# A graph layer kernel: pairs of chunks share a PSUM bank and a signal, one-hots are made two hands ahead, and two copies are left out

## What was changed

The products of two chunks go into the two halves of one PSUM bank and raise one signal; two banks alternate, as before. SEL holds two hands, and a hand's one-hots are made while the hand two before it is added, with one signal per hand. Loop A transposes XN itself and not a copy (XS); loop B multiplies by QT itself and not by a copy (QS). In loop A both tiles of a pair are transposed into one bank and evacuated by one ScalarE copy, and the keys' exponentials and sums of both tiles are one operation each. Most signals of a tile become signals of a pair, and waits for the value 0 are left out. W2H and W2L lie elsewhere in SBUF, HFH and HFL are each split into two tensors, and one wait is added in `scale_w2`.

```diff
-        SEL = sb("SEL", [P, HAND, P])
+        SEL = sb("SEL", [P, 2, HAND, P])
...
 # GpSimd, gather(c)
-                if r:
-                    pool.wait_ge(chunk_mm[k % 2], (c - RC) // 2 + 1)
+                if r and k % 2 == 0:
+                    pair = (c - RC) // 2
+                    pool.wait_ge(chunk_mm[pair % 2], pair // 2 + 1)
...
 # ScalarE, loop A
-                for s in slots:
-                    act.wait_ge(a_tp[s], i)
-                    act.copy(XS[:, s, :], XN[:, tile(2 * i + s)]).then_inc(a_xs[s], 1)
-                for s in slots:
-                    act.wait_ge(a_tp[s], i + 1)
+                act.wait_ge(a_tp, i + 1)
+                if i:
                     act.wait_ge(q_done, i)
-                    act.copy(XT[:, :, s, :], bank[s][:, 0:C].rearrange("p (c n) -> p c n", n=P)).then_inc(a_xt[s], 1)
+                act.copy(XT[:, :, 0:m, :], bank[0][:, 0:m * C].rearrange("p (s c n) -> p c s n", c=CC, n=P)).then_inc(a_xt, 1)
...
 # ScalarE, loop B: b_query and its calls are gone
-                    act.copy(QS[:, s, :, :], QT[:, :, toks(2 * i + s)]).then_inc(qs_ready[s], 1)
...
 # VectorE
+            def select(t, k):
+
+                at = bass.ds(t * HAND + k, 1)
+                ins = V.tensor_scalar(SEL[:, t % 2, k, :], iota[:, :], SLO[:, at], SW[:, at], ALU.is_equal, ALU.mult)
+                if k == HAND - 1:
+                    ins.then_inc(sel_ready, 1)
+
+            def add(base, c):
+
+                pair, half = divmod(c, 2)
+                if half == 0:
+                    dve.wait_ge(chunk_mm[pair % 2], pair // 2 + 1)
+                if c:
+                    dve.wait_ge(x_added, c)
+                xt = X[:, bass.ds(base[c % RC], C)]
+                V.tensor_tensor(xt, bank[6 + pair % 2][:, half * C:(half + 1) * C], xt, ALU.add).then_inc(x_added, 1)
+
+            def hand(base, r, h, ks=range(HAND)):
+
+                t = r * HANDS + h
                 for k in ks:
+                    add(base, t * HAND + k)
+                    if t + 2 < COLS // HAND:
+                        select(t + 2, k)
...
 # TensorE
+            def hand(r, h, js=range(HAND // 2)):
+
+                t = r * HANDS + h
+                for j in js:
+                    pair = t * (HAND // 2) + j
+                    if j == 0:
+                        pe.wait_ge(sel_ready, t + 1)
                         pe.wait_ge(gathered[h], r * (16 * HAND) + 16 * HAND)
+                    if pair >= 2:
+                        pe.wait_ge(x_added, 2 * (pair - 1))
+                    for u in range(2):
+                        k = 2 * j + u
+                        ins = T.matmul(bank[6 + pair % 2][:, u * C:(u + 1) * C], SEL[:, t % 2, k, :], RING[:, h * HAND + k, :],
+                                       start=True, stop=True)
+                    ins.then_inc(chunk_mm[pair % 2], 1)
...
-                        ins = T.matmul(bank[1 + s][:, c * VE:(c + 1) * VE], QS[:, s, c, :], KVM[:, c, :], start=True, stop=True)
-                    ins.then_inc(t_done[s], 1)
+                        ins = T.matmul(bank[1 + s][:, c * VE:(c + 1) * VE], QT[:, c, toks(2 * i + s)], KVM[:, c, :], start=True, stop=True)
+                ins.then_inc(t_done, 1)
...
 # VectorE, feed-forward stage, scale_w2
                 dve.wait_ge(wb_done, 1)
+                dve.wait_ge(w1_split, 1 + TOPK)
```

More of the change, by code:

```diff
@@ L227, in gps_layer_program @@
         FW2 = sb("FW2", [P, NH, C])
-        HFH = sb("HFH", [P, 2, NH, BLK], f32r)
-        HFL = sb("HFL", [P, 2, NH, BLK], f32r)
+        HFH0 = sb("HFH0", [P, NH, BLK], f32r)
+        HFL0 = sb("HFL0", [P, NH, BLK], f32r)
+        W2H = sb("W2H", [P, NH, C], f32r)
+        W2L = sb("W2L", [P, NH, C], f32r)
+        HFH = [HFH0, sb("HFH1", [P, NH, BLK], f32r)]
+        HFL = [HFL0, sb("HFL1", [P, NH, BLK], f32r)]
         bank = [ctx.enter_context(nc.psum_tensor(f"bank{n}", [P, 512], f32)) for n in range(8)]
@@ L277, in gps_layer_program @@
         gathered = [sem(f"gathered{h}") for h in range(HANDS)]
-        sel_ready = [sem(f"sel_ready{s}") for s in range(2)]
+        sel_ready = sem("sel_ready")
         chunk_mm = [sem(f"chunk_mm{s}") for s in range(2)]
[L280 to L284, removed]
+        x_added = sem("x_added")
+        a_tp = sem("a_tp")
+        a_xt = sem("a_xt")
         kv_done = [sem(f"kv_done{s}") for s in range(2)]
[L286 to L290, removed]
+        nk_ready = sem("nk_ready")
+        ek_ready = sem("ek_ready")
+        ks_ready = sem("ks_ready")
+        kvacc_done = sem("kvacc_done")
         q_done = sem("q_done")
@@ L297, in gps_layer_program @@
         kvm_ready = sem("kvm_ready")
-        qs_ready = [sem(f"qs_ready{s}") for s in range(2)]
-        t_done = [sem(f"t_done{s}") for s in range(2)]
+        t_done = sem("t_done")
         var1 = sem("var1")
@@ L302, in gps_layer_program @@
         nm1 = sem("nm1")
-        x1_ready = [sem(f"x1_ready{s}") for s in range(2)]
+        x1_ready = sem("x1_ready")
         x1tp = sem("x1tp")
@@ L307, in gps_layer_program @@
         hs_ready = sem("hs_ready")
-        y_done = [sem(f"y_done{s}") for s in range(2)]
-        y_used = [sem(f"y_used{s}") for s in range(2)]
+        y_done = sem("y_done")
+        y_used = sem("y_used")
         var2 = sem("var2")
@@ L450, in _ @@
             for e in range(NE):
-                sp.wait_ge(chunk_mm[0], (e + 1) * RC)
+                sp.wait_ge(chunk_mm[0], (e + 1) * (RC // 2))
                 sp.dma_start(FW1A[:, e, :, :], exp_w1[e, :, :].rearrange("(c p) f -> p c f", p=P)).then_inc(up_in, 16)
@@ L653, in _ @@
             for s in range(2):
-                act.wait_ge(xn_kept[s], PAIRS + (s == 0))
                 act.wait_ge(g_done[s], PAIRS + (s == 0))
             def loop_a(i, slots):
-                for s in slots:
-                    act.wait_ge(a_tp[s], i)
-                    act.copy(XS[:, s, :], XN[:, tile(2 * i + s)]).then_inc(a_xs[s], 1)
-                for s in slots:
-                    act.wait_ge(a_tp[s], i + 1)
+                m = len(slots)
+                act.wait_ge(a_tp, i + 1)
+                if i:
                     act.wait_ge(q_done, i)
-                    act.copy(XT[:, :, s, :], bank[s][:, 0:C].rearrange("p (c n) -> p c n", n=P)).then_inc(a_xt[s], 1)
+                act.copy(XT[:, :, 0:m, :], bank[0][:, 0:m * C].rearrange("p (s c n) -> p c s n", c=CC, n=P)).then_inc(a_xt, 1)
+                if i:
+                    act.wait_ge(ks_ready, i)
+                    act.wait_ge(kvacc_done, i)
                 for s in slots:
                     act.wait_ge(kv_done[s], i + 1)
-                    act.wait_ge(ks_ready[s], i)
-                    act.activation(NK[:, s, :], bank[2 + s][:, 0:C], ACT.Relu, scale=-1.0).then_inc(nk_ready[s], 1)
+                    nk = act.activation(NK[:, s, :], bank[2 + s][:, 0:C], ACT.Relu, scale=-1.0)
+                    if s == slots[-1]:
+                        nk.then_inc(nk_ready, 1)
                     act.activation(KR[:, s, :], bank[2 + s][:, 0:C], ACT.Relu)
[L671 to L674, removed]
+                    act.copy(VX[:, s, :, 0:P], bank[2 + s][:, C:2 * C].rearrange("p (c n) -> p c n", n=P))
+                act.wait_ge(nk_ready, i + 1)
+                act.activation(EXK[:, 0:m, :], NK[:, 0:m, :], ACT.Exp, scale=-1.0).then_inc(ek_ready, 1)
                 n = len(slots) * P
@@ L677, in loop_a @@
                 act.wait_ge(q_done, i + 1)
-                act.wait_ge(qt_ready, i)
+                if i:
+                    act.wait_ge(qt_ready, i)
                 act.activation(NQ[:, :, 0:n], q, ACT.Relu, scale=-1.0).then_inc(nq_ready, 1)
@@ L701, in b_normalise @@
                 act.wait_ge(nm1, i + 1)
-                act.wait_ge(x1tp, i)
+                if i:
+                    act.wait_ge(x1tp, i)
                 for s in slots:
-                    act.activation(XS[:, s, :], TX[:, s, :], ACT.Identity, bias=NM2[:, s:s + 1],
-                                   scale=RS2[:, 0, s:s + 1]).then_inc(x1_ready[s], 1)
+                    ins = act.activation(XS[:, s, :], TX[:, s, :], ACT.Identity, bias=NM2[:, s:s + 1],
+                                         scale=RS2[:, 0, s:s + 1])
+                ins.then_inc(x1_ready, 1)
             def b_hidden(i, slots):
@@ L709, in b_hidden @@
                 act.wait_ge(x1tp, i + 1)
-                for s in range(2):
-                    act.wait_ge(y_done[s], i)
+                if i:
+                    act.wait_ge(y_done, i)
                 turned = bank[0][:, 0:len(slots) * C].rearrange("p (s c n) -> p s c n", n=P, c=CC)
                 for c in range(CC):
-                    act.activation(XT[:, c, 0:len(slots), :], turned[:, :, c, :], ACT.Identity,
-                                   bias=L1B[:, c:c + 1], scale=L1G[:, c:c + 1]).then_inc(x1t, 1)
+                    ins = act.activation(XT[:, c, 0:len(slots), :], turned[:, :, c, :], ACT.Identity,
```

(125 more changed lines are left out.)

15 lines of the change are left out of this document (3 added, 12 removed).

## What the kernel has to compute

```python
xn = layernorm(x)                                    # x: 3125 x 256
# graph part: 53125 edges
h = segment_sum(edge_weight[:, None] * xn[dst], src, 3125)
gnn = h @ gnn_W.T + gnn_b
# linear attention, 8 heads, all 3125 nodes as one sequence
q, k, v = split(xn @ Wqkv.T); q, k = elu(q) + 1, elu(k) + 1
kv = einsum('shd,shm->hmd', k, v); z = 1 / (q . sum(k) + 1e-6)
x1 = layernorm(q . kv * z + xn) * ln1_g + ln1_b
mix = layernorm(gelu(x1 @ W1.T + b1) @ W2.T + b2 + x1) * ln2_g + ln2_b
x = x + gnn + mix
# router: one mean over all nodes, top 2 of 8 experts
out = x + layernorm(experts(layernorm(x)) + layernorm(x)) * gamma + beta
```

## Where the time went without the edit

| what | value |
|---|---|
| measured | 1008.76 us |
| profiled execution, its own time | 1006.54 us |
| its span | 1004.8 us |
| busy | PE 814.5 us (81%), DVE 725.8 us (72%), POOL 577.5 us (57%), ACT 391.7 us (39%) |
| L547, gathers (POOL) | 444 of 958 ns, 425.2 us busy |
| L1456, one-hot matmuls (PE) | 888 of 440 ns, 292.3 us busy |
| L1034, adds to X (DVE) | 444 of 425 ns, 188.5 us busy |
| L1026, one-hots (DVE) | 444 of 362 ns, 160.4 us busy |
| chain that ended last | PE 49%, POOL 14%, DVE 13%, DMA 11%, issue 10% |

### Profiler output for the unedited kernel

One profiled execution on the slowest core, in us unless ns is written; L12 is line 12 of the kernel. 1 busy time (PEld: TensorE's weight loads), 2 busy tenths in 40 slices (PEclk: granted clock), 3 DMA queues, 4 the chain that ended last, 5 costly groups with the idle time before them and its releaser, 6 DMA issues.

```text
span 1004.8 us, 15834 instructions
## 1 busy us (share of the span) xinstructions
PE 814.5 (81%) x4284; PEld 596.3 (59%) x4284; DVE 725.8 (72%) x1969; ACT 391.7 (39%) x979; POOL 577.5 (57%) x633
## 2 busy tenths in 40 slices
PE   0496599996778797877877888877887789999996
PEld 0373398985444454444444565554555444999996
DVE  7999977873556555655656787877787687867785
ACT  0560489982222222322222422323233234666652
POOL 3366233433777777777777777777777700433342
PEclk9989899999899898999998999999899898999999
DMA  8120000000343434343443434333333631000000
GB/s 250 42 89 0 1 1 0 0 0 22 105 125 101 125 105 127 105 125 105 123 123 107 126 105 126 105 105 106 105 105 105 85 30 53 12 23 22 28 28 24
DMA packets 39161, 77.28 MB, mean 77 GB/s; under 512 B 9859, under 2 KB 22584, under 8 KB 39096
## 3 DMA queue, kind: packets, MB, share of 16 engines
q0 software_dynamic: 21312, 58.22, 21.7%
q1 hardware_dynamic: 17784, 18.29, 5.7%
HBM read 70.00 MB, written 6.48 MB: 76 GB/s over the span
## 4 chain that ended last, share of the span: by engine, by line
PE 49%; POOL 14%; DVE 13%; DMA 11%; issue 10%; DVEq 1%; ACT 1%; SPq 0%; POOLq 0%
PE bank L1456 15%; POOL RING L547 14%; PE bank L1620 13%; DMA RING<-xg_rows,SIX 10%; PE bank L1423 10%; PE bank L1474 2%; DVE X L1034 2%; DVE SC L871 2%; PE bank L1543 1%; DMA X<-in_x 1%; DVE SLOT L959 1%; PE bank L1429 1%; PE bank L1430 1%; PE bank L1480 1%; PE bank L1589 1%
## 5 line engine op out<-in xcount | busy, mean ns | idle before, releaser
L547 POOL DMA_INDIRECT RING<-xg_rows,SIX x444 | 425.2, 958 | 149.8 <-issue 114.2
L1456 PE MATMUL bank<-RING,SEL 128*128 128x256 f32 x888 | 292.3, 440 | 114.3 <-DMA RING<-xg_rows,SIX 70.5
L1034 DVE TENSOR_TENSOR X<-bank,X 128x256 f32 x444 | 188.5, 425 | 181.7 <-PE bank L1456 168.2
L1456 PEld LDWEIGHTS bank<-RING,SEL 128*128 128x128 f32 x888 | 152.6, 205 | 240.9 <-issue 229.9
L1026 DVE TENSOR_SCALAR SEL<-iota,SLO,SW 128x128 f32<-128x128 f32 x444 | 160.4, 362 | 0.0
L1423 PEld LDWEIGHTS bank<-OI,AS 128*128 128x128 f32 x832 | 98.1, 197 | 14.9 <-DVE AS L991 9.8
L1423 PE MATMUL bank<-OI,AS 128*128 128x128 f32 x832 | 98.3, 280 | 9.1 <-DVE AS L991 9.1
L535 POOL TENSOR_TENSOR AS<-LH,EPC 128x832 f32<-128x832 f32 x32 | 50.0, 1582 | 88.5 <-DVE LH L983 88.2
L627 ACT ACTIVATE LD<-iota,LANE 128x128 f32<-128x128 f32 x208 | 62.5, 388 | 41.5 <-DVE LANE L971 41.1
L798 ACT ACTIVATE HF<-bank,FB 128x256 f32<-128x256 f32 (+1 forms) x104 | 49.5, 476 | 37.7 <-PE bank L1620 31.9
L565 POOL TENSOR_TENSOR RS<-VE,mhalf 128x1 f32<-128x1 f32 x25 | 15.5, 619 | 79.4 <-DVE VE L1303 79.4
(11 more groups left out here) (261 smaller groups left out, 1543.9 us busy)
## 6 DMA issues: line engine op xcount, KB each, us to landing
RING<-xg_rows,SIX POOLq DMA_INDIRECT x444, 2.8
FW1A<-in_exp_w SPq DMA_DIRECT2D x8, 512.0 KB, 4.0
X<-in_x SPq DMA_DIRECT2D x1, 3200.0 KB, 13.6
xg_rows<-XGS SPq DMA_DIRECT2D x12, 256.0 KB, 2.1
out<-YO SPq DMA_DIRECT2D x24, 128.0 KB, 1.7
FW<-in_exp_w SPq DMA_DIRECT2D x2, 512.0 KB, 4.6
QKVW<-in_qkv_wT SPq DMA_DIRECT2D x1, 768.0 KB
GW<-in_gnn_wT SPq DMA_DIRECT2D x1, 256.0 KB, 13.7
```

The lines of the kernel that those rows point to most:

```text
L547: pool.indirect_dma_start(RING[:, at, :], None, xg_dram, bass.IndirectOffsetOnAxis(ap=SIX[:, c:c + 1], axis=0)).then_inc(gathered[at // HA ...
L1034: V.tensor_tensor(xt, bank[6 + s][:, 0:C], xt, ALU.add).then_inc(x_added[s], 1)
L1456: T.matmul(bank[6 + s][:, 0:C], SEL[:, k, :], RING[:, h * HAND + k, :], start=True, stop=True).then_inc(chunk_mm[s], 1)
```

## Measured

Slower: a run takes 0.69% more time than it did.

The kernel got slower: 1014.90 us (median of 10 runs, 1012.09 to 1018.63) against 1008.34 us before (10 runs, 1006.30 to 1009.73). The ratio is 1.0069, 95% interval 1.0052 to 1.0086, so 5 to 9 us. The time lies above the predicted range. The experiments ran in two other groups of runs, in which the kernel before took 1006.02 and 1007.66 us, so each ratio there is to the kernel before in the same group.

What follows compares the result with a forecast made beforehand. The prediction took GpSimd's issue of 444 gathers to bound the kernel between 245 and 804 us. Its terms were 0 + 0 + 0.5 us on 1008.8; it forecast 1009.0 us, range 1006.5 to 1011.0.

Steps and rivals of the forecast that it cites:

- the end of the loop: After the last gather: adds start when a pair is done, first add about 0.6 us later; tail 0.3 to 0.8 us longer.
- What sets the time: Between 245 and 804 us, GpSimd's issue rate of 444 gathers bounds the kernel; savings on other engines gain nothing.
- 444 x 1.25 = 555 us stays whatever the other engines do: Gather loop: GpSimd never really waits for TensorE, so gathers keep their 1.25 us beat; change 0 us.
- The feed-forward stage behind it has the same work: Stage after the loop's tail: work unchanged, so 0 us in the sum.
- The strongest way to slower: Gather loop: pair signals delay TensorE, one gather waits in each of 25 rounds, 0.3 us each: 1016 us; slower by over 0.2%: 0.10.
- its place in the ring: Gather loop: the place a later gather fills, freed by a matmul; the first 18 gathers have no wait in the code.

## Review

### Why the prediction was wrong

I forecast no change, 1009.0 us, and 5 to 9 us more were measured (1014.90 against 1008.34 us). My sum was 0 for the gathers, 0.5 for the end of the loop and 0 for the feed-forward stage. The traces show +6.0, -0.4 and +2.7 us there.

- **What sets the time was right.** GpSimd issues 444 gathers, one after the other, from 244 to 805 us, and the rest follows the last one. The change's savings on the other engines gained nothing: ScalarE is 17 us less busy, VectorE 17 us less, and TensorE 22 us less, and the gathers' idle time is the same 150 us.
- **The step that failed: "444 x 1.25 = 555 us stays whatever the other engines do".** The gathers do not wait for a signal of the other engines, but they stand while VectorE runs an operation with both operands in SBUF. **The main cause of the slowdown is that the change moved two such sums of loop A (KS and QT, which make the features of the keys and of the queries, 1.3 us together) to a worse moment against the gathers' beat.** Before, they mostly began 0.2 to 0.6 us after a gather's start, and the next gather took 1.1 to 1.5 us. After, they mostly began 0.8 to 1.1 us after one, and the next took 1.7 to 2.0 us. The gathers that met them were 3.4 us too long before and 7.8 us after; all gathers together were 5.9 us longer, and the last began 6.0 us later after the first.
- **What shows it.** With the two sums reading one operand from PSUM, and nothing else changed but the waits that this needs, the new kernel took 1005.68 us, a little less than the old one beside it (1006.02 us); the same edit in the old kernel brought 2.7 us (1003.36 against 1006.02 us). With two useless operations ahead of the sums, which only move them 0.68 us later, the new kernel was 2.8 us behind the old one (1010.41 against 1007.66 us) and not 6.6: more work, about 4 us faster. With the keys' sum cut in two operations again it stayed at 1014.88 us, so the merging is not the cause. Nor is it the kind of operation: the adds that put the mix into X are of the kind that did no harm with one operand in PSUM, but have both in SBUF, and gathers beside them took up to 1.19 us.
- **The warning stood in the profile before.** The mean gather took 958 ns where an undisturbed one takes 946 ns. The difference is some 5 us over 444 gathers, and 3.4 us of it was in gathers of up to 1.5 us beside VectorE's sums. I read the median beat and took 444 x 1.25 = 555 us, where 559.2 us were to be seen between the first and the last start.
- **The second step that failed: "The feed-forward stage behind it has the same work".** It has, but not in the same places. The experts' second product ran at 119.0 ns per matmul and not 113.3, at the full granted clock in both, 2.7 us in all. With nothing but those places changed (and one wait added that lies ahead of the product), the old kernel showed the same 119.0 ns and 2.7 us in this product; its time rose by 1.5 us, interval 0.2 to 2.8 us.
- **The end of the loop: right in kind, not in size.** I expected the adds of the last hand to start about 0.6 us later, as they wait for a pair of products, and 0.5 us more in the sum. They began 0.4 us later behind the hand's first matmul, but the statistics behind them began 0.1 us earlier, so nothing was left of it. In other traces that stretch varies by 2 us, so half a microsecond either way is not resolved.
- **The strongest way to slower was the wrong one.** I named a gather that waits for its place in the ring because TensorE signals in pairs. No gather idled more than 0.31 us inside the loop. That its 1016 us lies close to the measured time is chance.
- **Still open.** Why the sums' moment moved was not isolated, but the traces narrow it down. From the first matmul of the hand ahead of the sums to the sums it is nearly the same: mostly 4.70 us before (0.73 to the first add, 3.97 from there) and 4.77 us after (1.16 and 3.61), so what the change did in between accounts for 0.07 us only. What moved is the start of that hand on TensorE. In all 12 rounds of both kernels it comes straight behind loop A's matmuls for keys and values, 0.7 us or more after the hand's rows have landed. It comes 4.4 to 7.7 us after the start of the hand's last gather in the old kernel, and 3.6 to 5.7 us in the new one. So TensorE gets to it sooner, and it is likely, though no run shows it, that the work saved in loop A moved the sums into the worse place. Nor is it clear when a gather gets in between two sums. In the old kernel with the two operations added it did in three of four rounds with such a late start. That kernel took 1007.92 against 1007.66 us, where I had expected 3 to 5.5 us more.

### What to carry to other kernels

When GpSimd's DMA issue sets the pace, look at the longest of its instructions, not only at the median and the idle time, and lay what VectorE does at that moment beside them. Sums with both operands in SBUF then cost the critical path, even where VectorE has time to spare; letting one operand come straight from PSUM was worth 7 to 9 us in the new kernel (9.3 us between the first and the last gather) and 2.7 us in the old one. And when a tensor of a TensorE-bound stage moves in SBUF, compare the matmul pitch there.

### What the runs showed of the hardware

- Gathers (indirect DMAs of 128 rows) are issued every 1.25 us, 0.95 us busy and 0.30 us idle. One that starts during a sum with both operands in SBUF ends 0.82 us after it, and can take up to 2.0 us across two sums in a row. A sum of the same size with one PSUM operand, or statistics with one SBUF operand, leaves it at 0.95 us. Some gathers beside one-hots, which take two values per partition from SBUF beside their one tensor, also end about 0.82 us behind them and take up to 1.03 us (the first of all 1.21 us); why is open.
- Matmuls of 128x256 with a weight load each follow at 113.3 ns or at 119.0 ns in most groups of 24, at the same granted clock of 1.00, by where their operands lie in SBUF; the weight load shows 188 or 192 ns. The same places do not always give 113.3 ns: in the kernel before, the first three and the last three of the 25 groups of this product ran at 118 to 122 ns. The Trainium skill, "TensorE: Matmul & The Clock Gate", section "Step-by-step: what each phase is for", says that loading the next weights takes no read bandwidth from the running matmul; no run here shows whether the two compete, only that the places count.
